# Self-attention: four sum groups, four accumulating transfers a stage, keys head by head, loads in mid-stage

## What was changed

The denominator now has four sum groups instead of three, so that `add_up` has 16 products instead of 12 and a stage has four accumulating transfers instead of five. The buffers no longer alternate between even and odd stages. In the SyncE queue the queries of three stages on and the next group's keys stand behind the inverse's traffic; keys are loaded one head in each of the first three stages of a group, and the fourth head's at the end of the third.

```diff
@@ -1272,14 +1272,11 @@
     rounds = stages // round_stages
 
     n_pairs = n_k // 2
-    n_sums = 3
+    n_sums = 4
     sum_block, take_sum_after = 1, 2 * per_block - 1
     invert_at, max_sent_after = (3, 1), 55
 
     items = [(a, s, k0) for a in range(heads) for s in range(SUB) for k0 in range(0, keys, TOK)]
-
-    def sum_parts(c):
-        return (0, 1, 2, 3) if c % 2 == 0 else (2, 1, 0, 3)
 
     first_of = [[] for _ in range(blocks)]
     for n in range(n_items):
@@ -1423,24 +1420,30 @@
                             ge(sp, weighted_done, n_k * i + k_set * (j + 1), alone=True)
                             load_v(g + 1, j)
 
-                    if number is None or number < stages - 3:
-                        ge(sp, second_done, n_seconds * i, alone=True)
-                        ge(sp, q_loaded[(c + 1) % 2], 48 * (round_stages // 2 * r + (c + 2) // 2), alone=True)
-                        load_q(r, c + 3)
-                    if qt == 0 and not last_group:
-                        for a in range(heads):
-                            load_k(g + 1, (c // stages_per_group + 1) % 2, a)
+                    def load_next_k(heads_now):
+                        if not last_group:
+                            for a in heads_now:
+                                load_k(g + 1, (c // stages_per_group + 1) % 2, a)
+
+                    ge(sp, second_done, n_seconds * i)
                     if qt == 0 and number != 0:
-                        ge(sp, weighted_done, n_k * i, alone=True)
+                        ge(sp, weighted_done, n_k * i)
                         load_v(g, 3)
                     if number != 0:
                         send_sums(i - 1)
                     v_free(0)
                     if number != 0:
                         spread_inverse(i - 1)
+                    if number < stages - 3:
+                        ge(sp, q_loaded[(c + 1) % 2], 48 * (round_stages // 2 * r + (c + 2) // 2))
+                        load_q(r, c + 3)
+                    if qt < 3:
+                        load_next_k([qt])
                     v_free(1)
                     if number != 0:
                         store_out(r, c - 1)
+                    if qt == 2:
+                        load_next_k([3])
                     v_free(2)
 
                 for a in range(heads):
@@ -1476,47 +1479,35 @@
                     nc.gpsimd.tensor_tensor(to, expo[:, t % p_slots], expo[:, (t + 1) % p_slots], ALU.add).then_inc(
                         pair_done, 1)
 
-                def add_half(i, p, u, half, part):
+                def add_half(i, p, half, part):
                     ge(pool, pair_done, n_pairs * i + p + 1, alone=True)
                     pool.dma_start(part_sum[:, half].rearrange("p a t -> p (a t)"),
                                    part_sum[:, part].rearrange("p a t -> p (a t)"), accum_op=ALU.add).then_inc(
-                        half_added[u], 16)
+                        half_added[half], 16)
 
                 def divide(i):
                     ge(pool, inverse_loaded, 16 * heads * (i + 1))
                     ge(pool, weighted_read, i + 1)
                     nc.gpsimd.tensor_tensor(mean[:], inverse[:], mean[:], ALU.mult).then_inc(mean_done, 1)
 
-                def add_pairs(i, c):
-                    h0, h1, p0, p1 = sum_parts(c)
-                    ge(pool, half_added[0], 48 * i)
-                    add_pair(i, 0, part_sum[:, h0])
-                    ge(pool, total_done, n_sums * (i - 1) + 1)
-                    add_pair(i, 1, part_sum[:, h1])
-                    ge(pool, total_done, n_sums * i)
-                    add_pair(i, 2, part_sum[:, p0])
-                    add_half(i, 2, 0, h0, p0)
-                    add_pair(i, 3, part_sum[:, p1])
-                    add_half(i, 3, 1, h1, p1)
+                def add_pairs(i):
+                    for p in range(4):
+                        ge(pool, total_done, n_sums * (i - 1) + p + 1)
+                        add_pair(i, p, part_sum[:, p])
+                        if p >= 2:
+                            add_half(i, p, p - 2, p)
                     if not (isinstance(i, int) and i == 0):
                         divide(i - 1)
-                    ge(pool, half_added[0], 48 * i + 16)
-                    add_pair(i, 4, part_sum[:, p0])
-                    add_half(i, 4, 0, h0, p0)
-                    ge(pool, half_added[1], 32 * i + 16)
-                    add_pair(i, 5, part_sum[:, p1])
-                    add_half(i, 5, 1, h1, p1)
-                    ge(pool, half_added[0], 48 * i + 32)
-                    add_pair(i, 6, part_sum[:, p0])
-                    add_half(i, 6, 0, h0, p0)
-                    ge(pool, half_added[1], 32 * i + 32)
-                    add_pair(i, 7, part_sum[:, p1])
-
-                add_pairs(0, 0)
-                add_pairs(1, 1)
-                for r in range(1, stages // 2):
-                    add_pairs(2 * r, 0)
-                    add_pairs(2 * r + 1, 1)
+                    for p in range(4, n_pairs):
+                        half, part = p % 2, 2 + p % 2
+                        ge(pool, half_added[half], 32 * i + 16 * (p // 2 - 1))
+                        add_pair(i, p, part_sum[:, part])
+                        if p < n_pairs - 2:
+                            add_half(i, p, half, part)
+
+                add_pairs(0)
+                for i in range(1, stages):
+                    add_pairs(i)
                 divide(stages - 1)
 
             @block.tensor
@@ -1581,21 +1572,18 @@
 
                 def add_up(r, c):
                     i = round_stages * r + c
-                    h0, h1, _, p1 = sum_parts(c)
                     if isinstance(i, int) and i == stages - 1:
                         pe.wait_ge(exp_done, n_seconds * stages)
                     else:
                         second_free(round_stages * r + c + 1, "total")
-                    for n, part in enumerate((h1, p1, h0)):
-                        if n == 0:
-                            ge(pe, half_added[1], 32 * (i + 1))
-                        elif n == 1:
-                            ge(pe, pair_done, n_pairs * (i + 1))
+                    for n in range(n_sums):
+                        if n < 2:
+                            ge(pe, half_added[n], 32 * (i + 1))
                         else:
-                            ge(pe, half_added[0], 48 * (i + 1))
+                            ge(pe, pair_done, n_pairs * i + n_pairs - n_sums + n + 1)
                         for a in range(heads):
                             cols = slice(a * HEAD_DIM, (a + 1) * HEAD_DIM)
-                            mm = nc.tensor.matmul(total[cols], ones[:], part_sum[:, part, a],
+                            mm = nc.tensor.matmul(total[cols], ones[:], part_sum[:, n, a],
                                                   start=n == 0, stop=n == n_sums - 1)
                         mm.then_inc(total_done, 1)
```

## The program it belongs to

```python
xn = layer_norm(x, ln0_w, ln0_b)
q, k, v = jnp.split(xn @ qkv_w.T, 3, axis=-1)        # 16 heads of 32 each
attn = jnp.einsum('bhnd,bhmd->bhnm', q, k) * SCALE
attn = jax.nn.softmax(attn, axis=-1)
sa = _merge(jnp.einsum('bhnm,bhmd->bhnd', attn, v)) @ sa_proj_w.T
x = x + sa
```

## Where the time went without the edit

| | |
|---|---|
| time, median of 3 runs | 3579.81 us (3579.37 to 3590.01) |
| profiled execution: time, span | 3583.4 us, 3581.6 us |
| granted TensorE clock over the span | 0.942 of full speed |
| busy: PE, DVE, ACT, POOL | 3285.9, 2083.3, 1542.4, 1628.4 us |
| first pass, second pass on PE | 857.5 us, 829.2 us (2048 matmuls each) |
| weighing on PE | 503.4 us |
| pair sums on GpSimd | 256 of 4656 ns, 1190.4 us |
| accumulating transfers | 160 of 1024 KB, median 7.7 us from issue to landing |
| keys' loads, queries' loads | 96 and 93 of 256 KB, median 13.8 us and 6.4 us to landing |

### Profiler output for the unedited kernel

One profiled execution on the slowest core, in us unless ns is written; L12 is line 12 of the kernel. 1 busy time (PEld: TensorE's weight loads), 2 busy tenths in 40 slices (PEclk: granted clock), 3 DMA queues, 4 the chain that ended last, 5 costly groups with the idle time before them and its releaser, 6 DMA issues. The chain is left out here.

```text
span 3581.6 us, 44623 instructions
## 1 busy us (share of the span) xinstructions
PE 3285.9 (92%) x16448; PEld 2138.4 (60%) x16448; DVE 2083.3 (58%) x3635; ACT 1542.4 (43%) x2826; POOL 1628.4 (45%) x539
## 2 busy tenths in 40 slices
PE   7998999999999999999999658998868599999999
PEld 5885555555555555555554246565526488878887
DVE  4445877777877777787776126667746532222222
ACT  2321566666666666666666313434423321111111
POOL 0001688878878788787888422333332100000000
PEclk9997899999999999999999778999958799999999
DMA  4546468576675857676666453443335721111110
GB/s 170 180 167 186 91 139 177 125 163 148 139 154 128 189 123 164 133 153 148 132 136 131 112 148 101 121 117 121 98 105 209 254 103 48 47 48 47 47 47 24
DMA packets 200514, 454.43 MB, mean 127 GB/s; under 512 B 34113, under 2 KB 57223, under 8 KB 176751
## 3 DMA queue, kind: packets, MB, share of 16 engines
q1 hardware_dynamic: 173167, 282.80, 25.9%
q0 software_dynamic: 23040, 167.78, 23.5%
q10 hardware_dynamic: 4096, 1.06, 0.1%
HBM read 154.47 MB, written 102.82 MB: 72 GB/s over the span
## 5 line engine op out<-in xcount | busy, mean ns | idle before, releaser
L1703 DVE TENSOR_REDUCE self_part_max<-self_first 128x1 f32<-128x512 f32 x2048 | 1250.7, 680 | 342.7 <-PE self_first L1535 342.6
L1476 POOL TENSOR_TENSOR self_part_sum<-self_expo 128x2048 f32<-128x2048 f32 x256 | 1190.4, 4656 | 273.5 <-DMA self_part_sum<-self_part_sum 184.6
L1653 ACT ACTIVATE self_expo<-self_second 128x512 f32<-128x512 f32 x2048 | 1039.9, 625 | 501.5 <-PE self_second L1565 492.6
L1535 PE MATMUL self_first<-self_k,self_q 96*128 96x512 f32 x2048 | 857.5, 426 | 24.6 <-DMA self_k<-k_t 12.5
L1565 PE MATMUL self_second<-self_q,self_k 98*128 98x512 f32 x2048 | 829.2, 407 | 13.9 <-DVE self_max_low L1715 7.0
L1535 PEld LDWEIGHTS self_first<-self_k,self_q 96*128 96x128 f32 x2048 | 398.6, 195 | 319.1 <-DVE self_part_max L1703 174.4
L1578 PE MATMUL self_weighted<-self_expo,self_v_sb 128*32 128x512 f32 x4096 | 503.4, 610 | 0.0
L1565 PEld LDWEIGHTS self_second<-self_q,self_k 98*128 98x128 f32 x2048 | 387.7, 190 | 181.5 <-ACT self_expo L1653 55.8
L2043 DVE CAST mlp_h_high<-mlp_h 128x512 fp32r<-128x512 f32 x128 | 54.8, 428 | 508.6 <-PE mlp_out_sum L61 507.4
L2018 ACT ACTIVATE mlp_h<-mlp_hidden_sum,mlp_b_col 128x512 f32<-128x512 f32 x128 | 88.0, 688 | 604.2 <-PE mlp_hidden_sum L61 604.1
L1578 PEld LDWEIGHTS self_weighted<-self_expo,self_v_sb 128*32 128x32 f32 x4096 | 108.3, 110 | 236.5 <-ACT self_expo L1653 127.8
(11 more groups left out here) (162 smaller groups left out, 3899.5 us busy)
## 6 DMA issues: line engine op xcount, KB each, us to landing
self_part_sum<-self_part_sum POOLq DMA_DIRECT2D x160, 1024.0 KB, 7.7
self_k<-k_t SPq DMA_DIRECT2D x96, 256.0 KB, 13.8
self_q<-q_t SPq DMA_DIRECT2D x93, 256.0 KB, 6.4
cross_q<-cross_r_high SPq DMA_DIRECT2D x256, 64.0 KB, 2.0
qkv_x<-in_x SPq DMA_DIRECT2D x8, 1024.0 KB, 5.5
v<-qkv_v_sb SPq DMA_DIRECT2D x32, 256.0 KB, 2.0
q_t<-qkv_r_high SPq DMA_DIRECT2D x32, 256.0 KB, 2.0
q_t<-qkv_r_low SPq DMA_DIRECT2D x32, 256.0 KB, 2.3
```

The lines of the kernel that those rows point to most:

```text
L1476: nc.gpsimd.tensor_tensor(to, expo[:, t % p_slots], expo[:, (t + 1) % p_slots], ALU.add).then_inc(pair_done, 1)
L1535: nc.tensor.matmul(first[:, n % f_ring], q[0:base, c % q_slots, a, s * P:(s + 1) * P], k[0:base, c // stages_per_group % 2, a, k0:k0 + TOK ...
L1653: nc.scalar.activation(expo[:, t % p_slots, a], second[:, s_slot[n]], ACT.Exp, scale=scale).then_inc(exp_done, 1)
L1703: nc.vector.tensor_reduce(part_max[:, a * SUB + s, k:k + 1], first[:, n % f_ring], AX_X, ALU.max).then_inc(first_read, 1)
```

## Expected

TensorE was taken to set the pace in self-attention. From 3579.8 us, less 41 us lost at key loads, plus 29.5 for the fourth sum group, plus 5 for residual waits, it forecast 3573 us, range 3560 to 3592.

## Measured

The edit hardly moved the run time (-0.4%).

The changed kernel takes 3572.79 us (median of 9 runs, 3568.26 to 3576.98); the kernel before took 3587.5 us over the nine runs made beside it. The ratio is 0.996, 95% interval 0.9949 to 0.9971: a gain of about 15 us (10 to 18).

What follows compares the result with a forecast made beforehand.

Steps and rivals of the forecast that it cites:

- the whole 41 us of lost time: Self-attention, six key loads: keys queued ahead of the softmax sums cost TensorE 41 us, nearly all regained by moving them behind.
- One transfer less buys nothing on TensorE: Self-attention stages: cutting accumulating transfers from 160 to 128 in all was claimed to gain TensorE no time.
- The fourth group: Sum products on TensorE: a fourth sum group adds 0.92 us a stage, 32 times, 29.5 us in all.
- The 5 us for residual waits: GpSimd's chain of adds and transfers: later start and mid-stage loads eat most of its slack, so 5 us were added.
- the slack of that chain: GpSimd's adds and transfers: an estimated 5 us left before the last pair is due; if used up, 32 us of waits.
- a change within 0.3%: Whole kernel time: chance 0.40 of staying within 0.3%, against 0.38 for faster by more and 0.22 for slower.

## Review

### Why the prediction was right in its time and wrong in its cause

**The main cause.** The kernel got faster because the softmax sums no longer wait for a fifth accumulating transfer. Before, the sum of pair 6 had to be folded into its group by a 1 MB transfer before the last sum products could run, some 12 us into the next stage. At each of the six key loads that had sums behind them, the transfer landed 14.8 to 16.8 us after its issue, where the median of all is 7.7, and TensorE stopped for 13.5 us in all. With the new sum groups alone, and the old queue order, the kernel took 3579.67 us against 3588.96 of the kernel before beside it (ratio 0.998), and the sum products waited for no pair and no transfer. In the self-attention stages, from the first to the last start of a sum product, that is 1582.8 us for 1587.9, with some 27 us more of products: 32 of the 39 us that were lost there came back. With the changed kernel and a fifth 1 MB transfer added back (into DRAM), but with no sum waiting for it, the stages took 1575.7 us against 1575.4 of the changed kernel.

**The queue order is only the second part, and gave nothing without the first.** The forecast ascribed the whole 41 us of lost time to keys standing ahead of the sums in the SyncE queue, and the gain to their moving behind them. This step failed. With the new order alone the kernel took 3586.77 us (0.9996 of before): VectorE's wait was gone, but the sum products now waited 29.1 us for pair 7 and the fifth transfer. On top of the new sums the new order brings about 7 us (3579.67 to 3572.79 us, and 1582.8 to 1575.4 us in the stages). The wait table of the kernel before already named both its waits, with 13.5 us of the sum products for an accumulating transfer above 12.1 us for VectorE. The forecast explained the smaller one and let it stand for both.

**A third part, not isolated.** Part of why the new order works with the new sums may be that the products of pair 7's group now run fourth in the sum instead of second. In 11 of the changed kernel's 32 stages pair 7 ended 1.0 to 2.5 us after the first sum product, too late for second place (0.86 us) and in time for fourth (2.58 us). In second place it would, by an estimate from these times, have held TensorE for 9 us in all. No run changes this alone, and the forecast doesn't name it.

**"One transfer less buys nothing on TensorE".** This step failed outright; it is the main cause. It judged the transfer by its load. Behind the new queue order the load is indeed worth little: a fifth transfer that no sum waits for made the first 28 stages 2.6 us longer (1428.0 against 1425.4 us) and the kernel 4 us by the medians (3576.89 against 3572.79). Behind the old one it may be worth more: without the fifth transfer TensorE's wait for VectorE fell from 12.1 to 3.9 us with the keys where they were, a cause that is argued and not isolated. What counts most is the place: the last link of a chain of adds and transfers, ahead of products that TensorE runs in order.

**The 41 us.** The forecast had 41 us lost at the key loads and nearly all of it coming back; the size held. The changed sum products wait for no pair, so 1575.4 us is close to the stages' work alone. Less 31 x 0.86 us for the fourth group, that gives 1548.7 us for three groups, and the kernel before took 1587.9: 39 us lost. About 28 us of it were idle (16.3 us for transfers and pairs, 12.1 for VectorE); the slower clock behind the stops accounts for the rest. The quiet stages of the kernel before give the same without the changed kernel: each takes 50.0 us, and 28 stages took 1441.5 us, 41 more than 28 x 50.0. The changed kernel's 28 took 1425.4 us, where 28 x 50.86 is 1424.1, so all but about 1 us came back.

**The fourth group.** Forecast 0.92 us a stage, 29.5 us. In the timeline it is 0.86 us, some 27 us of work, and the balance 39 - 27 agrees with the 12.5 us by which the stages got shorter. But with the fourth group's products alone left out, and so an eighth of the softmax sum, the kernel took 3561.49 us and its stages only 12.4 us less, since TensorE then caught up with GpSimd's last pair and waited for it 10.4 us. The price holds as a term of this sum and not as what its removal would give.

**The 5 us for residual waits.** The forecast added them for sums that wait for GpSimd's chain of adds and transfers. They weren't there: the changed kernel's sum products wait for no pair and no accumulating transfer. The forecast was right that the slack of that chain becomes thin (the last pair ends up to 2.5 us into the sum products, and a TensorE with 0.86 us a stage less to do runs into it), but not that it runs out. This term was mis-sized by its whole 5 us.

**The time.** 3573 us was forecast and 3572.79 measured, but part of this is luck. The forecast started from 3579.8 us, the median of three runs, and over nine runs the kernel before took 3587.5. The change in time was under-forecast by half, 7 us where about 15 were measured, and a change within 0.3% was called a little likelier than the 0.4% gain that came.

### What to carry to other kernels

When a wait table names two releasers for one engine, explain both before putting the whole loss down to one; here the larger one was the one to undo first. A fold that saves TensorE under a microsecond of products cost more than it saved here, as the last link ahead of work that runs in order: such a chain may be worth ending one link earlier, with one group more for TensorE to add, the group that is ready last in the last place. And where an engine's work fills another's slack, removing the work gives back only what the slack leaves, here about 12 of 27 us.

### What the runs showed of the hardware

An accumulating transfer of 1 MB from SBUF to SBUF landed in 6.9 us at best, and in up to 17.8 us where all four heads' keys were loaded behind the sums; without the fifth transfer, and with the old queue, none took more than 10.0 us. With the keys at the front of the queue, those of one head (768 KB) were enough to hold the sum products for up to 3.1 us, and those of two heads for up to 4.9 us.

A stop of TensorE of some 3 us costs more than itself: behind one of 2.91 us the next 16 weighing products took 3.55 us for 1.92, at a granted clock of 0.53, and the stretch of 50 us around another had a granted clock of 0.93. In the changed kernel each 50 us stretch between 400 and 1900 us had 1.00, to two digits.

The phases behind self-attention, with the same code in all kernels, took 1559.0 to 1570.8 us from the last sum product to the end. A change of 10 us in one phase is read better from that phase than from the whole, and best from several executions.
